# Attention scores with stationary keys, VectorE block transposes, and a value product one unit late

### What is the reference?

```python
NHEAD, NKV, HDIM = 32, 8, 128
G = NHEAD // NKV                       # 4 query heads use one key head
q = (query @ Wq + bq).reshape(B, L, NKV, G, HDIM)      # B = 32, L = 64, 512 features in
k_, v_ = jnp.split(kv @ Wkv + bkv, 2, axis=-1)
k = k_.reshape(B, Lk, NKV, HDIM)                       # Lk = 64
v = v_.reshape(B, Lk, NKV, HDIM)
scores = jnp.einsum('blkgd,bmkd->bkglm', q, k) * scale
attn = jax.nn.softmax(scores, axis=-1)
o = jnp.einsum('bkglm,bmkd->blkgd', attn, v).reshape(B, L, NHEAD * HDIM)
return o @ Wo + bo
...
x = x + _L0_xattn_ref(_layernorm(x, axis=-1), ctx_4096, ...)
x = x + _L0_ffn_ref(_layernorm(x, axis=-1), ...)
```

### Which lines change?

- Scores: keys are stationary (64 high and 64 low columns of one sequence, 128), all four heads' queries move (256 columns). The result has keys on partitions: rows 0 to 63 from the high keys, rows 64 to 127 from the low ones. ScalarE copies one half across, VectorE adds the other: two sequences lie in the two halves of the partitions.
- Softmax: VectorE transposes blocks of 32 x 32, takes the maximum of 32 keys; the other 32 keys' maximum is fetched by four small ScalarE copies across partitions and joined. The sum goes the same way. Then VectorE transposes the blocks back. TensorE's transposes of the probabilities go.
- Value product: three passes of 64 rows (v high by p high, v low by p high, v high by p low), alternating the two halves of the partitions, each half into a PSUM bank of its own. The low parts of p are made by GpSimd.
- Order: the second half of the softmax of u and the value product of u are done in unit u+1, the output projection of u in unit u+2. Projections rotate through 4 PSUM banks in place of 2; scores have 2 in place of 4. The scores are made in two parts with other work between.

```diff
-    def scores(u, first):
+    def scores(u, c, first):
...
-                for b in range(UB):
-                    for hp in range(HP):
-                        dst = att_s[:, b * HP + hp]
-                        q_h, q_l = (q[:, b, 2 * hp:2 * hp + 2, :].rearrange("p h l -> p (h l)") for q in (qT_h, qT_l))
-                        mm(dst, q_h, kT[:, :, b, :], start=True, stop=False)
-                        last = mm(dst, q_l, kT[:, :, b, :], start=False, stop=True)
+                if not first or c > 0:
+                    pe.wait_ge(s_added, u * 2 + c)
+                for b in range(4 * c, 4 * c + 4):
+                    dst = att_s[:, b // 2 % 2, b % 2, :]
+                    q_h, q_l = (q[:, b].rearrange("p h l -> p (h l)") for q in (qT_h, qT_l))
+                    mm(dst, kT[:, b].rearrange("p i l -> p (i l)"), q_h, start=True, stop=False)
+                    last = mm(dst, kT[:, b].rearrange("p i l -> p (i l)"), q_l, start=False, stop=True)
...
-            def outputs(u):
...
-                    mm(dst, v_h[:, b, :], probs, start=True, stop=False)
-                    last = mm(dst, v_l[:, b, :], probs, start=False, stop=True)
+            def outputs(u, c, two):
+                pe.wait_ge(v_low, u + 1)
+                pe.wait_ge(p_low, u * 2 + c + 1)
+                for n in range(2 * c, 2 * c + 2):
+                    for v, p in ((v_h, pT_h), (v_l, pT_h), (v_h, pT_l)):
+                        for i in range(2):
+                            keys_of = slice(i * L, (i + 1) * L)
+                            last = mm(two[:, i, n % 2 * G * L:(n % 2 + 1) * G * L], v[keys_of, n, :], p[keys_of, n, :],
+                                      start=p is pT_h and v is v_h, stop=p is pT_l)
...
             def unit(g, T, first):                       # TensorE
-                queries(g, T, u, 0)
-                outputs(u)
-                ...
-                out_project(u, out_task(u, 0), out_slot(0), 0)
-                scores(u, first)
-                for i in range(1, UT):
-                    out_project(u, out_task(u, i), out_slot(i), i)
-                turn_probs(u, first)
+                for h in range(G):
+                    queries(g, T, u, h)
+                ...
+                    out_project(u - 2, out_slot(0), 0)
+                scores(u, 0, first)
+                ...
+                    outputs(u - 1, 0, turn)
+                ...
+                    out_project(u - 2, out_slot(1), 1)
+                scores(u, 1, first)
+                ...
+                    for i in range(2, UT):
+                        out_project(u - 2, out_slot(i), i)
+                ...
+                    outputs(u - 1, 1, turn)
...
+            def copy_half(u, c):                         # ScalarE
+                act.wait_ge(scores_filled, u * 4 + 2 * c + 2)
+                act.copy(half[L:P, c], att_s[L:P, :, 0, :])
+                act.copy(half[0:L, c], att_s[0:L, :, 1, :]).then_inc(half_copied, 1)
...
+            def s_add(u, c):                             # VectorE
...
+                nc.vector.tensor_tensor(whole[0:L], att_s[0:L, :, 0, :], half[L:P, c], ALU.add)
+                nc.vector.tensor_tensor(whole[L:P], att_s[L:P, :, 1, :], half[0:L, c], ALU.add).then_inc(s_added, 1)
...
+                nc.vector.transpose(low_or_x[:, cols], sT[:, cols]).then_inc(s_turned, 1)
...
+            def p_turn(u, c):
...
+                nc.vector.transpose(sT[:, cols], low_or_x[:, cols]).then_inc(p_turned, 1)
```

More of the change, by code:

```diff
@@ L38 @@
 UB = UTOK // L
+PAIRS = UB // 2
+QR = 32
 UT = UTOK // P
@@ L355, in _, with values_at @@
                         load_x(t)
+            def values_at(g, T, i):
+                rows = values_dram[bass.ds(g * L, L), T * UB * HD:(T + 1) * UB * HD]
+                return rows.rearrange("k (n i d) -> k i n d", i=2, d=HD)[:, i]
             def unit(g, T, first):
@@ L367, in unit @@
                             sp.wait_ge(kv_stored[m % SLOTS], kv_value[m])
-                    sp.wait_ge(scores_filled, u * UB // 2)
+                    sp.wait_ge(k_low, u)
                 sp.dma_start(k_raw.rearrange("p b l -> p (b l)"),
                              keys_dram[bass.ds(g * HD, HD), T * UTOK:(T + 1) * UTOK]).then_inc(k_loaded, 16)
+                if not first:
+                    load_values(g if T > 0 else g - 1, (T + UNITS - 1) % UNITS, u)
                 if T == 0:
@@ L382, in unit, with load_values @@
                     load_w(step + 1, wq_v, (g + 1) * (G * HD))
[L384 to L391, removed]
+            def load_values(g, T, u):
+                if not isinstance(u, int) or u > 1:
+                    sp.wait_ge(v_low, u - 1)
                 for i in range(2):
-                    sp.dma_start(v_raw[i * L:(i + 1) * L].rearrange("p b d -> p (b d)"),
-                                 values_dram[bass.ds(g * L, L), T * UB * HD:(T + 1) * UB * HD]).then_inc(v_loaded, 16)
+                    sp.dma_start(v_raw[i * L:(i + 1) * L], values_at(g, T, i)).then_inc(v_loaded, 16)
             unit(0, 0, True)
@@ L427, in split_w, with split_wo @@
                 low(w_l[:, c, :], raw[:, c, :], w_h[:, c, :]).then_inc(w_low, 1)
-            def split_wo(step):
-                for c in range(KC):
+            def split_wo(step, chunks):
+                for c in chunks:
                     pool.wait_ge(wo_high, step * KC + c + 1)
@@ L456, in unit @@
                 last_group = isinstance(g, int) and g == NKV - 1
-                if T == 1:
-                    split_wo(step)
-                pool.wait_ge(k_high, u + 1)
[L460 to L466, removed]
+                if not first:
+                    normalise(u - 1, 0)
+                if T == 2:
+                    split_wo(step, [0])
+                if not first:
+                    shift(u - 1, 1)
+                if T == 2:
+                    split_wo(step, range(1, KC))
+                pool.wait_ge(k_high, u + 1)
+                low(kT[:, :, 1, :], k_raw[:], kT[:, :, 0, :]).then_inc(k_low, 1)
+                if not first:
+                    probs_low(u - 1, 0)
+                    values_low(u - 1)
+                    normalise(u - 1, 1)
                 if T == UNITS - 1 and not last_group:
                     split_w(step + 1, 0)
-                normalise(u, 0)
-                normalise(u, 1)
+                if not first:
+                    probs_low(u - 1, 1)
                 if T == UNITS - 1 and not last_group:
-                    for c in range(1, KC):
-                        split_w(step + 1, c)
+                    split_w(step + 1, 1)
+                    split_w(step + 1, 2)
+                if T == UNITS - 1 and last_group:
+                    root("f", 0)
+                shift(u, 0)
+                if T == UNITS - 1 and not last_group:
+                    split_w(step + 1, 3)
             for j in range(STEPS):
                 root("x", 4 * j)
-                split_wo(j)
+                split_wo(j, range(KC))
                 if j == 0:
@@ L492, in _ @@
                 unit(NKV - 1, T, False)
+            normalise(NU - 1, 0)
+            shift(NU - 1, 1)
+            probs_low(NU - 1, 0)
+            values_low(NU - 1)
+            normalise(NU - 1, 1)
+            probs_low(NU - 1, 1)
+            root("f", 4)
             root("f", TILES - 8)
@@ L521, in query_high @@
                 act.wait_ge(ring_filled, q_task(u, h) + 1)
-                high(qT_h[:, :, h, :], ring[:, q_slot(u, h), :].rearrange("p (b l) -> p b l", l=L),
+                high(qT_h[:, :, h, :], ring[:, q_slot(h), :].rearrange("p (b l) -> p b l", l=L),
                      g_bias[:, h:h + 1]).then_inc(q_high, 1)
[L525 to L537, removed]
+            def probs_high(u, c):
+                act.wait_ge(p_turned, u * 2 + c + 1)
+                high(chunk_of(pT_h, c), sT[:, c * D:(c + 1) * D]).then_inc(p_high, 1)
+            def values_high(u):
+                act.wait_ge(v_loaded, u * 32 + 32)
+                high(v_h[:], v_raw[:]).then_inc(v_high, 1)
@@ new lines, in outputs_high, with swap @@
+            def outputs_high(u, c, two):
+                for i in range(2):
+                    act.wait_ge(o_filled, u * 4 + 2 * c + i + 1)
+                    high(out_rows_of(oT_h, c, i),
+                         two[:, i, :].rearrange("p (n h l) -> p n h l", n=2, l=L)).then_inc(o_high, 1)
+            def swap(dst, src, blocks):
+                for q in (0, 2):
+                    act.copy(dst[q * QR:(q + 1) * QR, blocks], src[(q + 1) * QR:(q + 2) * QR, blocks])
+                    last = act.copy(dst[(q + 1) * QR:(q + 2) * QR, blocks], src[q * QR:(q + 1) * QR, blocks])
+                return last
@@ L543, in unit @@
                 if not first and not second:
-                    probs_high(u)
+                    outputs_high(u - 2, 1, turn)
+                if not first:
+                    values_high(u - 1)
+                    swap_max(u - 1, 1)
+                if T == 2:
```

(169 more changed lines are left out.)

227 lines of the change are left out of this document (130 added, 97 removed).

### What did one profiled run look like?

One profiled execution on the slowest core, in us unless ns is written; L12 is line 12 of the kernel. 1 busy time (PEld: TensorE's weight loads), 2 busy tenths in 40 slices (PEclk: granted clock), 3 DMA queues, 4 the chain that ended last, 5 costly groups with the idle time before them and its releaser, 6 DMA issues.

```text
span 1190.4 us, 16458 instructions
## 1 busy us (share of the span) xinstructions
PE 1160.9 (98%) x6093; PEld 987.3 (83%) x6093; DVE 641.0 (54%) x1084; ACT 438.6 (37%) x730; POOL 397.7 (33%) x323
## 2 busy tenths in 40 slices
PE   7999999799999999999999999999999999999987
PEld 5888888688888888888888888888888888888785
DVE  4454552355555555555555555555555555556966
ACT  3111211443443344334434344444344344433320
POOL 2331451423443244224423342424244324422200
PEclk9999999899999999999999999999999999999988
DMA  8545545220212120202110121112021212121003
GB/s 292 177 124 190 165 124 132 63 80 28 62 27 63 28 62 26 62 26 68 36 54 26 62 62 26 27 61 62 26 71 34 62 26 62 27 46 27 1 2 142
DMA packets 56182, 81.58 MB, mean 69 GB/s; under 512 B 8608, under 2 KB 25032, under 8 KB 56144
## 3 DMA queue, kind: packets, MB, share of 16 engines
q1 hardware_dynamic: 56144, 81.06, 22.9%
HBM read 60.07 MB, written 20.97 MB: 68 GB/s over the span
## 4 chain that ended last, share of the span: by engine, by line
PE 93%; DVE 3%; DMA 2%; ACT 1%; issue 0%; SPq 0%; POOL 0%; DVEq 0%
PE ring L908 25%; PE ring L910 24%; PE ring L909 24%; PE att L1000 5%; PE att L999 5%; PE att L1022 3%; PE att L1023 2%; PE turn L1010 2%; PE turn L921 2%; DMA v_raw<-values_dram 1%; DMA raw<-in_L_xattn_Wkv_dram 1%; DVE pT L631 1%; DVE y L716 1%; PE att L909 0%; PE att L910 0%
## 5 line engine op out<-in xcount | busy, mean ns | idle before, releaser
L908 PE MATMUL ring<-xT_h,w_h 128*128 128x512 f32 x512 | 202.8, 396 | 0.0
L908 PE MATMUL ring<-wo_h,oT_h 128*128 128x512 f32 x512 | 202.2, 395 | 0.0
L910 PE MATMUL ring<-xT_h,w_l 128*128 128x512 f32 x512 | 200.0, 391 | 0.0
L910 PE MATMUL ring<-wo_h,oT_l 128*128 128x512 f32 x512 | 200.0, 391 | 0.0
L909 PE MATMUL ring<-xT_l,w_h 128*128 128x512 f32 x512 | 199.9, 390 | 0.0
L909 PE MATMUL ring<-wo_l,oT_h 128*128 128x512 f32 x512 | 199.4, 389 | 0.0
L720 DVE SCALAR_TENSOR_TENSOR qT_l<-ring,g_bias,qT_h 128x512 fp32r<-128x512 f32 x128 | 96.0, 750 | 171.9 <-ACT qT_h L502 170.9
L716 DVE TENSOR_TENSOR y<-ring,y 128x512 f32<-128x512 f32 x144 | 99.2, 691 | 139.7 <-PE ring L910 139.6
L502 ACT ACTIVATE qT_h<-ring,g_bias 128x512 fp32r<-128x512 f32 x128 | 88.2, 689 | 164.5 <-PE ring L910 164.1
L501 ACT ACTIVATE pT<-turn 64x512 fp32r<-64x512 f32 x128 | 76.0, 594 | 145.5 <-PE turn L1010 143.9
L437 POOL TENSOR_TENSOR s_mem<-s_mem,row_max 128x512 f32<-128x512 f32 x64 | 67.3, 1051 | 180.3 <-DVE row_max L705 180.3
(11 more groups left out here) (118 smaller groups left out, 1986.3 us busy)
## 6 DMA issues: line engine op xcount, KB each, us to landing
v_raw<-values_dram SPq DMA_DIRECT2D x64, 256.0 KB, 3.9
raw<-in_L_xattn_Wkv_dram SPq DMA_DIRECT2D x8, 1024.0 KB, 6.3
values_dram<-s_mem SPq DMA_DIRECT2D x64, 128.0 KB, 2.5
keys_dram<-s_mem SPq DMA_DIRECT2D x32, 256.0 KB, 2.5
raw<-in_L_xattn_Wq_dram SPq DMA_DIRECT2D x8, 1024.0 KB, 5.9
k_raw<-keys_dram SPq DMA_DIRECT2D x32, 256.0 KB, 3.1
raw<-in_L_xattn_Wo_dram SPq DMA_DIRECT2D x8, 1024.0 KB, 5.2
y<-in_ctx_dram SPq DMA_DIRECT2D x16, 256.0 KB, 4.5
```

What stands on the lines that cost most here:

```text
L908: mm(dst, stat[0], mov[0], start=start, stop=False)
L910: return mm(dst, stat[1], mov[0], start=False, stop=stop)
```

### How fast was the old version?

| what | value |
|---|---|
| time, median of 3 runs | 1191.35 us (1190.88 to 1195.38) |
| span of the profiled execution | 1190.4 us |
| TensorE matmul busy | 98% of the span |
| VectorE, ScalarE, GpSimd busy | 54%, 37%, 33% |
| chain of waits, share of TensorE | 93% |
| share of the chain: scores, L999 and L1000 | 5% and 5% |
| share of the chain: value product, L1022 and L1023 | 3% and 2% |
| share of the chain: transposes of probabilities, L1010 | 2% |
| longest TensorE wait | 6.2 us, L999 for the query parts of VectorE |
| TensorE waits at L908 for VectorE (y, then w_l) | 4.0 us and 2.8 us |

### What was predicted before the run?

TensorE's starts and their distance were taken to bound the attention units: 1.65 us saved a unit, 53 us over 32 units, plus most of a 4.0 us bank wait, gave 1134 us, range 1094 to 1158.

### Faster or slower?

Faster: a run takes 5.9% less time than it did.

The changed kernel takes 1123.15 us (median of 4 runs, 1119.72 to 1126.20), the kernel before 1192.76 us in the runs beside it (1190.88 to 1195.38). The ratio is 0.9412, 95% interval 0.9382 to 0.9442: 5.9% faster. The predicted 1134 us was 11 us too slow, and the range of 1094 to 1158 us holds the time. The four runs fell in two pairs, 1119.7 and 1120.3 us at a mean granted clock of 0.986, and 1126.0 and 1126.2 us at 0.982 and 0.983; the profile is that of the run of 1126.0 us.

The account below looks back on a forecast made before the run.

Parts of the forecast that it names:

- TensorE is the limit: Attention units: TensorE, busy 27.98 of 28.00 us, sets the pace; VectorE, at perhaps 18 of 26.5 us, stays below it.
- The feared wait for the two scores banks: Second scores of each unit wait for ScalarE and VectorE to read the banks; 3.5 us a unit uncovered gives about 1240 us.
- scores and transposes: Per unit, scores in 16 passes of 256 columns for 32 of 128 save 1.9 us; dropping eight transposes saves 0.87 us.
- the term of the value product: Per unit, 24 passes for 16 of the same columns cost 0.95 us more, if half-row passes run one after another.
- The side-by-side case: Value product: two row halves run at the same time, costing 1.4 us, not 2.85; kernel near 1095 us; chance 40%.
- the 1134 us case: Whole kernel with half-row passes one after another: 1.65 us saved a unit, 53 us over 32 units, plus the banks' gain.
- such switches: Attention units: two more switches of work and uneven steps lower the saving from 1.8 to 1.65 us a unit.
- the tail takes in four more output projections, moved and not added; they cover the last softmax: After the last unit: four output projections move there at no added work and hide the last softmax.
- four banks should remove most of the 4.0 us that L908 waited for y: Projection banks: four should remove most of the 4.0 us wait of L908 for y.

### Why was the prediction right, and where it was right only in sum?

**The main cause.** In the attention units TensorE has no gap, and what sets the time is the number of matmul starts, each with its weight load, at least 0.11 to 0.12 us apart up to 256 columns. The change makes the scores of a unit in 16 passes of 256 columns in place of 32 of 128. With that alone undone, each 256-column pass cut in two, the changed kernel took 1177.4 us in place of 1123.2: 54 us, and 1.65 us a unit. The eight transposes of the probabilities, 0.87 us a unit by the trace of before, went to VectorE, which had room: 28 us, an amount that no run took by itself. The value product cost nothing on balance (2.16 us a unit before, 2.20 after). These three make 2.48 us, and the unit fell from 28.46 to 25.99 us, by 2.47.

**Right: TensorE is the limit, and stays it.** The prediction had VectorE at 18 us of a 26.5 us unit; it is 18.4 of 26.0. A unit of delay covered the longer softmax. The feared wait for the two scores banks, up to 1240 us, came only in the first units: 4.4 us in all.

**Right but for one size: scores and transposes.** The prediction took 1.9 and 0.87 us a unit. The scores gave 1.65, since 128-column passes stand 0.11 us apart and not 0.12.

**Wrong: the term of the value product, "0.95 us more, if half-row passes run one after another".** They do not; the prediction gave side by side only 40%. With all 24 passes forced into the same half of the rows, which computes every second sequence from the keys and values of its neighbour, the kernel took 1172.2 us, 49 us more. The side-by-side case was also mis-sized. It put the value product at 1.4 us and the kernel near 1095 us, though its own terms (1.45 us less in 32 units than the 1134 us case) give 1088. The value product measured 2.20 us, since entering and leaving half-row work costs 0.39 us a group, 0.78 us a unit; the prediction had 0.15 us a unit for such switches. With 12 full-height passes in their place, which mix the two sequences of a pair and so compute something else, the kernel took 1098.5 us. The value product of before was not at its best either: in the middle of its 16 passes stood a break that cost 0.28 us. So the term is +0.04 us a unit, between the +0.95 and the -0.5 that were priced.

**Wrong: "the tail takes in four more output projections, moved and not added; they cover the last softmax".** The last stretch lost 10.7 us beyond what moved into it. By the two traces 3.2 us of that is idle time of TensorE (16.8 us in place of 13.6). Its longest new wait, and the passes behind it, in the timeline of the changed kernel:

```profile
1043.13 0.41 PE L1035 MATMUL banks<-ident,raw 8*128 8x8 f32 x4 [3.83 <-DVE y L820]
1043.73 0.62 PE L1022 MATMUL banks<-wo_h,oT_h 128*128 128x512 f32 x1 [0.19 <-DVE qT_l L706]
1044.15 0.63 PE L1023 MATMUL banks<-wo_l,oT_h 128*128 128x512 f32 x1
1044.58 0.63 PE L1024 MATMUL banks<-wo_h,oT_l 128*128 128x512 f32 x1
```

TensorE waits 3.83 us for a bank that VectorE, busy for 6.49 of 7 us, frees late. Then it comes back at the lower of its two levels, 1.2 in place of 2.4 GHz: its 512-column passes start 0.43 us apart in place of 0.23, while VectorE has next to nothing to do (0.87 us in 5). These are windows of the last stretch of the changed kernel: start and end, length, busy us (and instructions) of TensorE's matmuls, its weight loads, VectorE, ScalarE and GpSimd, then granted clock, DMA share and GB/s.

```profile
1036.00:1043.00 7.00, 3.31 (x16) 2.52 (x16) 6.49 (x18) 1.46 (x3) 1.70 (x2) 1.00 0.00 1
1043.00:1048.00 5.00, 4.68 (x16) 3.64 (x16) 0.87 (x3) 0.20 (x1) 0.56 (x1) 0.66 0.00 0
1082.00:1095.00 13.00, 10.29 (x50) 10.30 (x51) 5.34 (x13) 2.56 (x5) 0.00 (x0) 0.61 0.00 0
1095.00:1124.10 29.10, 21.68 (x84) 16.28 (x83) 17.15 (x42) 1.29 (x3) 0.00 (x0) 0.82 0.39 145
```

Most of the rest of the 10.7 us goes with the clock: the mean granted clock of the last stretch is 0.88 of full speed in place of 0.92. The greater part of the lower level lies not behind this wait but later, in the experts (0.61 and 0.82 from 1082 us on), where the kernel before had such a stretch too, a shorter one. Why it lasts longer is not shown, and one profile of each kernel does not say how much of it belongs to the change: the profiled run before had a mean clock of 0.990, the changed one 0.982, and two other runs of the changed kernel, at 0.986, took some 6 us less. With VectorE's statistics of four tiles moved behind the next addition, the 3.83 us wait fell to 0.55 us and the profiled span from 1124.1 to 1120.3 us; the timed runs, 1122.2 us, do not separate that from the changed kernel.

**Wrong: "four banks should remove most of the 4.0 us that L908 waited for y".** All of these waits lie in the last stretch. There TensorE still waits 3.0 us for additions to y ahead of projections, and the 3.83 us above came on top.

**How it came out near 1134 all the same.** Errors of both signs met. A unit without waits gained 2.47 us and not 1.65, which is 26 us in 32 units, and the shorter wait before the first scores gave 5 us more. Against that, waits in the first and last units took 7 us, the last stretch 11 us, and the credit of 4 us for the banks did not come. Together these leave 9 of the 11 us by which 1134 was too slow. The forecast's main case, half-row passes one after another, is the run with one half only, and it took 1172 us, 38 us more than forecast. Its unit gained 1.05 us (28.46 to 27.41) in place of 1.65, which is 19 of the 38 us; the last stretch and the waits in the first units make most of the rest. The sum was near, the parts were not.

**Under-rated: the banks.** What four banks do give is not in the prediction's sum. The whole change hangs on them: with the projections rotating through two banks, the changed kernel took 1194.2 us, ratio 0.9999. The kernel before needed no more than two; between its first and its last scores TensorE waited for no bank of the projections. In the new order VectorE makes the last addition of an output projection only after softmax steps that were postponed into the same unit. That no wait shows before a change says nothing of the order after it.

### What carries over to other kernels?

Where TensorE never stops, count the starts and the distance between them, not the columns: a pass of 128 columns was nearly as dear here as one of 256 (0.11 and 0.12 us), so let the operand move that makes a pass longer. Half-row passes are worth it if each stay in them is long enough to pay 0.39 us for going in and out; two stays of 12 passes only broke even with the 16 full passes before. When work is postponed, give it the banks that the longer hold needs, and look at what VectorE does first once the loop is over.

### What did the runs show of the hardware?

- Passes of two halves of the rows run at the same time, into two banks, 3 to 4 ns apart in the records; with all of them in one half the kernel took 49 us more. The Trainium skill, "TensorE: Matmul & The Clock Gate", section "Part 3: Packing small matmuls — row/col tiling", says that row tiles overlap with about 4 ns from start to start; by that rule, the trace agrees.
- They did so without being neighbours in the program: with three passes of one half ahead of the three of the other, the pairs stood 10 ns apart and the kernel took 1127.1 us, where forcing one half took 1172.2. The Trainium skill, in the same section of "TensorE: Matmul & The Clock Gate", holds that matmuls start and end strictly in program order. The records of this run and its time speak against that for passes in different halves of the rows, and the measurement decides.
- A stay in half-row passes costs 0.39 us, in four distances of some 0.1 us. The Trainium skill, "TensorEngine Tiling (Array Packing)", section "Key Properties", says that changing the tiling mode drains TensorE; by that rule, the trace agrees. With 12 full-height passes the long distances were gone.
- 128-column passes of fp32r start 0.11 us apart, 256-column ones 0.12, 512-column ones 0.23. The runs do not show what holds up the 128-column ones.
- A wait of 0.56 or 1.12 us costs 0.27 us beyond itself, at the full granted clock: the first 512-column pass after it adds 0.50 us to the chain in place of 0.23, and the next one starts 0.34 us after it.
